# Who fetches which source rows in a four-layer graph kernel: more rows through ScalarE's queue, a layer's last 32 edges through SyncE's

## The edit

- Chunk 781, the last, joins the chunks that SyncE fetches row by row, 32 rows of it, in all four layers.
- ScalarE's rows a tile, by layer: two 32 (8 and 24) as before, but cut at other places; three 12, 8 and 12 instead of 8, 8 and 8; four 12, 4 and 8 instead of 8 and 8. The 4 of layer four stand ahead of the wait for the tile's output. Registers for up to 16 rows are loaded at once instead of 8. By the lists in the code, ScalarE fetches 11, 11 and 8 chunks in layers two, three and four, before 11, 8 and 5.
- In layer four the activations of the gates start when the first four of six column groups are done, and the bias matmul of the last MLP stage is issued ahead of the wait for its input.
- For the last tile alone, six matmuls whose result nobody reads stand ahead of the first MLP stage, and one ahead of the second.

```diff
-ROW_CHUNKS = list(range(ROWS_FROM, CHUNKS, ROWS_EVERY))
+ROW_CHUNKS = [*range(ROWS_FROM, CHUNKS, ROWS_EVERY), CHUNKS - 1]
-OWN_BLOCKS = {1: (1, 3), 2: (2, 1), 3: (1, 1)}
+OWN_ROWS = {1: (8, 24), 2: (12, 8, 12), 3: (12, 4, 8)}
-BLOCK = 8
+LOAD = 16
...
+def rows_in(m):
+    return LASTE if ROW_CHUNKS[m] == CHUNKS - 1 else P
...
                 for m in range(2):
                     i = pe.matmul(o, wih[:, m, g * P:(g + 1) * P], tT[:, q, m, :],
                                   start=(m == 0), stop=(m == 1))
+                if c == 3:
+                    i.then_inc(s_zin, 1)
             i.then_inc(s_z, 1)
...
         def pe_w3(pe, t):
+            pe.matmul(pE[0:TN, 0:D], ones[0:1, 0:TN], b3r[0:1, :], start=True, stop=False)
             pe.wait_ge(s_w2c, t + 1)
-            pe.matmul(pE[0:TN, 0:D], z12[:, 1, :], w3[:, :], start=True, stop=False)
-            pe.matmul(pE[0:TN, 0:D], ones[0:1, 0:TN], b3r[0:1, :], start=False, stop=True).then_inc(s_w3, 1)
+            pe.matmul(pE[0:TN, 0:D], z12[:, 1, :], w3[:, :], start=False, stop=True).then_inc(s_w3, 1)
...
         def act_gates(a, k, t):
-            a.wait_ge(s_z, k + 1)
+            a.wait_ge(s_zin, t + 1)
...
+                if c == 4:
+                    a.wait_ge(s_z, k + 1)
...
-                        for p0 in range(0, P, 16):
+                        skip = P - rows_in(m)
+                        for p0 in range(skip, P, 16):
...
+            def own_rows(L, t, place):
+                if L not in OWN_CHUNKS:
+                    return
...
+                at = t * sum(OWN_ROWS[L]) + sum(OWN_ROWS[L][:place])
+                end = min(at + OWN_ROWS[L][place], P * len(OWN_CHUNKS[L]))
+                if t == 0 and place == 0:
+                    all_stored(a, L)
+                while at < end:
                     m, p0 = at // P, at % P
+                    n = min(end - at, P - p0, LOAD)
+                    at += n
...
                         act_turned(a, L, k, q)
-                        rows_in_wait(L, t)
+                        own_rows(L, t, 0)
...
                             act_turned_h(a, t)
-                            rows_between(L, t)
+                            own_rows(L, t, 1)
                             ready(a, s_y2, t)
                             act_y1(a, t)
-                            rows_behind(L, t)
+                            own_rows(L, t, 2)
...
                             store_rows(a, H[L + 1], Hs[:, t * D:(t + 1) * D], t, stored(t))
-                            rows_behind(L, t)
+                            own_rows(L, t, 1)
...
                             act_w2(a, t)
+                            own_rows(L, t, 1)
                             a.wait_ge(s_new, k + 1)
                             store_rows(a, out, ot[:, q, :], t, stored(t))
-                            rows_behind(L, t)
+                            own_rows(L, t, 2)
...
                     for j, stage in stages(L, TILES - 1).items():
+                        if L == LAYERS:
+                            for _ in range({9: 6, 11: 1}.get(j, 0)):
+                                pe.matmul(pA[:, 256:512], ident[:, :], wih[:, 0, 0:D], start=True, stop=True)
                         stage()
```

More of the change, by code:

```diff
@@ L44 @@
 ROWS_EVERY, ROWS_FROM = 44, 70
-ROW_CHUNKS = list(range(ROWS_FROM, CHUNKS, ROWS_EVERY))
+ROW_CHUNKS = [*range(ROWS_FROM, CHUNKS, ROWS_EVERY), CHUNKS - 1]
 NRC = len(ROW_CHUNKS)
-OWN_BLOCKS = {1: (1, 3), 2: (2, 1), 3: (1, 1)}
+OWN_ROWS = {1: (8, 24), 2: (12, 8, 12), 3: (12, 4, 8)}
 OWN_SLOTS = {1: 4, 2: 2, 3: 2}
 OWN_SEMS = 4
-BLOCK = 8
+LOAD = 16
 def own_last(L, m):
-    return ((m + 1) * P // BLOCK - 1) // sum(OWN_BLOCKS[L])
+    return ((m + 1) * P - 1) // sum(OWN_ROWS[L])
 def own_begin(L, m):
-    return m * P // BLOCK // sum(OWN_BLOCKS[L])
+    return m * P // sum(OWN_ROWS[L])
 def own_chunks(L):
-    every = ceil(P / BLOCK / sum(OWN_BLOCKS[L]) * PER_TILE)
+    every = ceil(P / sum(OWN_ROWS[L]) * PER_TILE)
     for c0 in range(every, CHUNKS):
@@ L143, in row_count @@
 def row_count(L, m):
-    return sum(16 * P for i in range(L + 1) for r in range(NRC)
+    return sum(16 * rows_in(r) for i in range(L + 1) for r in range(NRC)
                if r % ROW_SEMS == m % ROW_SEMS and (i, r) <= (L, m))
@@ L164, in last_reader @@
     return max(t for t in range(TILES) if s_low(t) <= c)
-OWN_EVERY = {i: own_chunks(i)[0] for i in OWN_BLOCKS}
-OWN_CHUNKS = {i: own_chunks(i)[1] for i in OWN_BLOCKS}
+OWN_EVERY = {i: own_chunks(i)[0] for i in OWN_ROWS}
+OWN_CHUNKS = {i: own_chunks(i)[1] for i in OWN_ROWS}
 def by_rows(L):
@@ L388, in gnn @@
         s_z = sem("s_z")
+        s_zin = sem("s_zin")
         s_add = sem("s_add")
@@ L661, in _ @@
                             for u in range(16):
-                                sp.dma_start(ring[p0 + u:p0 + u + 1, at:at + D].bitcast(U8),
+                                sp.dma_start(ring[p0 - skip + u:p0 - skip + u + 1, at:at + D].bitcast(U8),
                                              flat[:, bass.ds(rows[u], 4 * D)])\
@@ L785, in _ @@
                 e0 = (ROWS_FROM + 1 - ROWS_EVERY) * P
-                a.dma_start(sidx_sp[:, k, :], of[e0:e0 + NRC * ROWS_EVERY * P]
+                a.dma_start(sidx_sp[NRC - 1:NRC, k, :], of[E - P:E].rearrange("(a e) -> a e", a=1))\
+                    .then_inc(s_sidx_in, 16)
+                a.dma_start(sidx_sp[0:NRC - 1, k, :], of[e0:e0 + (NRC - 1) * ROWS_EVERY * P]
                             .rearrange("(m c e) -> m c e", c=ROWS_EVERY, e=P)[:, ROWS_EVERY - 1, :])\
@@ L838, in units @@
                     unit_rows(u)
-            def own_rows(L, t, u0, u1):
+            def own_rows(L, t, place):
+                if L not in OWN_CHUNKS:
+                    return
                 nodes, table = (N, (x, H[1], H[2])[L]) if L < LAYERS else (2 * N, MSG)
                 flat = table.rearrange("(a n) d -> a (n d)", a=1).bitcast(U8)
-                for u in range(u0, u1):
-                    at = (t * sum(OWN_BLOCKS[L]) + u) * BLOCK
+                at = t * sum(OWN_ROWS[L]) + sum(OWN_ROWS[L][:place])
[3 more added lines that the diff above has]
+                while at < end:
                     m, p0 = at // P, at % P
-                    if m >= len(OWN_CHUNKS[L]):
-                        return
+                    n = min(end - at, P - p0, LOAD)
+                    at += n
                     at0 = own_at[L][m % OWN_SLOTS[L]]
@@ L851, in own_rows @@
                     _, rows = nc.values_load_multi_w_load_instructions(
-                        sidx_own[L][m:m + 1, L // LAYERS, p0:p0 + BLOCK], engines=(mybir.EngineType.Activation,),
+                        sidx_own[L][m:m + 1, L // LAYERS, p0:p0 + n], engines=(mybir.EngineType.Activation,),
                         min_val=0, max_val=(nodes - 1) * 4 * D,
                         skip_runtime_bounds_check_because="the indices of the edges' sources")
-                    for e in range(BLOCK):
+                    for e in range(n):
                         a.dma_start(scr[p0 + e:p0 + e + 1, at0:at0 + D].bitcast(U8),
                                     flat[:, bass.ds(rows[e], 4 * D)]).then_inc(s_own[m % OWN_SEMS], 16)
[L859 to L870, removed]
             general = flag_of(a)
@@ L1059, in _ @@
             step(v.tensor_scalar(slot_of, slot_of, R - 1, None, ALU.bitwise_and))
-            v.wait_ge(s_sidx_in, 96)
+            v.wait_ge(s_sidx_in, 128)
             for of in (sidx_sp, *(sidx_own[i] for i in OWN_CHUNKS if i == LAYERS)):
```

## The computation

```python
h = jnp.maximum(_layernorm(x), 0.0); h = h.at[0].set(mask_embed)
for i in range(3):                                   # layers one to three (L = 0, 1, 2)
    agg = segment_sum(h[src], dst, num_segments=N) / deg
    z = agg @ Wl[i] + b[i] + h @ Wr[i]
    z = (z - rmean[i]) * rsqrt(rvar[i] + EPS) * gamma[i] + beta[i]
    h = (relu(z) if i != 2 else z) + h
x = x + h;  h = jnp.maximum(_layernorm(x), 0.0)
msgs = where(rel == r, relu(relu(h[src] @ W[r].T + b[r]) @ W[r].T + b[r]), msgs)   # r = 0, 1
gates = segment_sum(msgs, dst, N) @ W_ih.T + b_ih + b_hh                # layer four (L = 3)
i, f, g, o = split(gates, 4)
hn = sigmoid(o) * tanh(sigmoid(i) * tanh(g))
x = x + relu(relu(hn @ W1.T + b1) @ W2.T + b2) @ W3.T + b3
```

## Baseline

| what | us |
|---|---|
| time, median of 3 (3830.8 to 3835.28) | 3834.51 |
| the profiled execution's own time | 3832.05 |
| its span | 3830.1 |
| GpSimd busy | 2876.9 (75%) |
| TensorE matmuls busy | 2985.6 (78%) |
| VectorE busy | 1367.9 (36%) |
| ScalarE busy | 887.4 (23%) |

### Its profile

One profiled execution on the slowest core, in us unless ns is written; L12 is line 12 of the kernel. 1 busy time (PEld: TensorE's weight loads), 2 busy tenths in 40 slices (PEclk: granted clock), 3 DMA queues, 4 the chain that ended last, 5 costly groups with the idle time before them and its releaser, 6 DMA issues.

```text
span 3830.1 us, 66912 instructions
## 1 busy us (share of the span) xinstructions
PE 2985.6 (78%) x12911; PEld 2238.1 (58%) x12911; DVE 1367.9 (36%) x3894; ACT 887.4 (23%) x2117; POOL 2876.9 (75%) x3052
## 2 busy tenths in 40 slices
PE   3667676666787777787788888989998878788787
PEld 2455565555565555555566666666666656566565
DVE  7787777767211211111122222222221222222221
ACT  4665555555100000000011111111111111111111
POOL 7777777777777777777777777777777777777775
PEclk7888888888878888888899999999998998999999
DMA  8444334444444444444444444444443444444443
GB/s 205 115 115 116 115 116 115 115 115 116 131 118 118 117 117 117 116 118 118 117 123 130 130 129 130 130 130 130 133 127 115 117 116 116 116 115 117 115 115 93
DMA packets 223352, 465.04 MB, mean 121 GB/s; under 512 B 70907, under 2 KB 119026, under 8 KB 222944
## 3 DMA queue, kind: packets, MB, share of 16 engines
q0 software_dynamic: 145728, 398.13, 36.3%
q10 hardware_dynamic: 50234, 44.73, 3.9%
q1 hardware_dynamic: 26982, 17.85, 1.9%
HBM read 428.44 MB, written 32.00 MB: 120 GB/s over the span
## 4 chain that ended last, share of the span: by engine, by line
POOL 72%; issue 23%; PE 2%; ACTq 1%; DVE 0%; DMA 0%; ACT 0%; POOLq 0%; DVEq 0%
POOL both L714 72%; PE ps L1439 1%; ACTq L856 1%; PE pB L474 1%; ACTq L891 0%; ACTq L851 0%; DMA both<-msg_dram,idx 0%; PE pB L475 0%; DVE ust L1123 0%; PE pB L507 0%; DMA idx_first<-in_src_dram 0%; PE ps L1406 0%; PE pA L467 0%; ACT tT L530 0%; ACT both L561 0%
## 5 line engine op out<-in xcount | busy, mean ns | idle before, releaser
L1439 PE MATMUL ps<-both,onehot 128*125 x7200 | 2017.8, 423 | 455.3 <-DMA both<-h_dram,idx 233.1
L1439 PEld LDWEIGHTS ps<-both,onehot 128*125 128x125 f32 x7200 | 1385.8, 206 | 923.4 <-issue 735.3
L714 POOL DMA_INDIRECT both<-h_dram,idx x1453 | 1373.7, 945 | 443.1 <-issue 442.5
L714 POOL DMA_INDIRECT both<-in_x_dram,idx x757 | 717.1, 947 | 230.8 <-issue 230.8
L714 POOL DMA_INDIRECT both<-msg_dram,idx x731 | 692.8, 948 | 223.0 <-issue 222.7
L1105 DVE SCALAR_TENSOR_TENSOR onehot<-dstf,bound,pI 128x2250 f32<-128x2250 f32 x200 | 511.6, 2558 | 41.8 <-issue 41.8
L530 ACT COPY tT<-pA 128x500 f32<-128x500 f32 (+1 forms) x200 | 104.0, 520 | 1479.0 <-PE pA L467 1199.4
L828 ACT ACTIVATE both<-both,usc 128x256 f32<-128x256 f32 x782 | 401.9, 588 | 28.7 <-DVE usc L1144 28.3
L585 DVE TENSOR_SCALAR aggn<-ps,rdeg 125x256 f32<-125x256 f32 x150 | 72.6, 484 | 808.5 <-PE ps L1439 806.8
L1123 DVE BATCH_NORM_STATS2 ust<-both 128x6 f32<-128x256 f32 x782 | 280.0, 412 | 148.4 <-DMA both<-in_x_dram,idx 98.9
L467 PE MATMUL pA<-ident,aggn 125*128 125x125 f32 x400 | 93.7, 323 | 273.6 <-DVE aggn L585 272.8
(11 more groups left out here) (172 smaller groups left out, 2103.4 us busy)
## 6 DMA issues: line engine op xcount, KB each, us to landing
both<-h_dram SPq DMA_DIRECT2D x4352, 1.0 KB
both<-h_dram ACTq DMA_DIRECT2D x2432, 1.0 KB
both<-in_x_dram SPq DMA_DIRECT2D x2176, 1.0 KB
both<-msg_dram SPq DMA_DIRECT2D x2176, 1.0 KB
both<-h_dram,idx POOLq DMA_INDIRECT x1453, 3.1
both<-in_x_dram,idx POOLq DMA_INDIRECT x757, 3.0
both<-msg_dram,idx POOLq DMA_INDIRECT x731, 3.7
h_dram<-Hs ACTq DMA_DIRECT2D x100, 112.0 KB
```

Source lines behind the costliest of these rows:

```text
L714: g.indirect_dma_start(ring[:, at:at + D], None, table, bass.IndirectOffsetOnAxis(idx[:, c:c + 1], 0))\
L1439: i = pe.matmul(ps[q][0:TN, 0:n], onehot[:, q, j, :], both[:, bass.ds(offs[j], n)], start=(j == 0 and (L == 0 or t >= HEADS)), stop=(j == ...
```

## Expected

GpSimd was taken to bound the kernel from first gather to last. From 3834.5 us, minus 11.3 for nine gathers, minus 2.0 for the tail, plus 1.0 for ScalarE's lag: 3822.2 us, between 3816 and 3831 in 8 of 10 cases.

## Measured

Change in run time: -0.18%.

The changed kernel takes 3825.72 us (median of 14 runs, 3821.09 to 3833.95) beside 3832.65 us before (14 runs, 3830.8 to 3835.28). The ratio is 0.9982, with a 95% interval of 0.9975 to 0.9989: 6.9 us faster. The profiled execution of the change took 3823.66 us, with a span of 3821.9 us, so the two traces differ by 8.2 us.

What follows compares the result with a forecast made beforehand.

Steps and rivals of the forecast that it cites:

- What bounds the kernel: Whole kernel: GpSimd bounds it from the first gather to the last, at 1.25 us a chunk, hardly ever waiting.
- The first layer's gather buys nothing, the other nine pay in full: Gathers taken off GpSimd: the one in layer one saves nothing, the nine in layers two to four save 11.3 us.
- The tail, 2.0 us, and nothing for the filler matmuls: After the last gather: earlier gate activations and the moved bias matmul save 2.0 us together, filler matmuls nothing.
- ScalarE's loop in layer three just fits, or runs 0.2 us a tile behind: Layer three: eight more fetches a tile cost 2.8 us plus some 0.4 us of register loads, against idle 1.1 and 1.7.
- The lag is mostly recovered before GpSimd needs the stores; 1 us is charged: End of layer three: fetching ends at tile 44, so most of ScalarE's lag should be recovered; 1 us is charged.
- The starting point: Time of the kernel before, from which the forecast's terms were subtracted: 3834.5 us.
- Layer four's gathers: Layer four: ScalarE takes 8 chunks instead of 5 and SyncE the last; four gathers fewer, 1.25 us each.
- The strongest way to the other side: Layer three: ScalarE's loop becomes 19.3 us against 18.8, GpSimd waits about 18 us, total about 3839 us; slower given 0.06.

## Review

### Why the prediction was right in direction and too large in size

At the end of layer three GpSimd starts its last gather of the layer, then 29 gathers that need only the messages of the first 48 of 50 tiles, and then the first gather that needs the layer's last message store. Without waiting that is 30 times 1.25 us, 37.5 us. The store lands 2.2 to 2.5 us behind its issue in the traces in which GpSimd waited for it. So GpSimd waits when the stretch from its last gather to the issue of the last store is over some 35 us (one trace each):

| kernel | last gather to issue of the last store, us | GpSimd's waits for message stores, beyond its usual gaps, us |
|---|---|---|
| before | 35.0 | 0 |
| the change | 38.9 | 3.9 |
| the change, layer three back at 24 rows a tile | 34.4 | 0 |
| the change, layer three's fetches ended four tiles earlier | 38.7 | 3.7 |
| the change, its 32 rows in places of 8, 8 and 16 | 73.3 | 38.4 |
| before, with layer three's 32 rows alone | 40.2 | 5.1 |
| the change once more, on another chip | 41.6 | 6.3 |

The kernel before stood exactly at the edge. The change's 3.9 us more have three parts: 1.25 us because the layer's last chunk is no longer a gather, 1.5 us of TensorE's lag (16.4 us from the gather of the last chunk but one to the last tile's turned rows, before 14.9), and 1.1 us in the last tile's stages, whose matmuls were busy 15.5 us instead of 14.5. Whether the last part comes from the change is not shown.

- **The main cause of the measured outcome.** The kernel is 6.9 us faster (ratio 0.9982) because GpSimd, which sets the pace at 1.25 us a gather, issues ten gathers less, and the tail is 2.5 to 3.5 us shorter; of the 12.5 us that the gathers are worth, over half (6.8 us) does not reach the last gather. The largest loss is at the end of layer three, where GpSimd waits 4.5 us, 3.9 more than its usual gaps, for message stores that were never in its way before.
- **What bounds the kernel.** Said: GpSimd, from the first gather to the last. Right for layers one, two and four. In layer three GpSimd still issues without a stop, but what stands behind it is paced by ScalarE, and that decides when the layer ends: TensorE's waits for gathered rows there fell from 80.4 to 14.7 us, and those for ScalarE rose from 8.3 to over 70.
- **The first layer's gather buys nothing, the other nine pay in full.** The first half is right. The first gather of layer two started at 967.44 us instead of 967.33, and the wait ahead of it grew from 4.1 to 6.1 us. The second half missed that layer three's last chunk is in the same place: before the change TensorE's last wait for a gather of that layer ended at 2841.89 us, 13.5 us ahead of the start of the layer's last gather.
- **The tail, 2.0 us, and nothing for the filler matmuls** (matmuls whose result nobody reads, put into waits of the last tile). Right in kind and low. With the edits of the tail alone the kernel took 3829.3 us instead of 3832.8 (ratio 0.999, 0.9981 to 0.9999). From the last sums to the issue of the last store 2.9 us went. In the last stages TensorE's granted clock was 0.69 before (3818.0 to 3826.6 us), so it stood at each of its two levels, 1.2 and 2.4 GHz, for part of the time; a wait of 3.3 us (3817.0 to 3820.3 us) came ahead. It was 1.00 after (3812 to 3818 us), with the fillers in that wait: the last weight matmul took 0.70 us instead of 1.19. The Trainium skill, "TensorE: Matmul & The Clock Gate", "Part 1: The HAM clock gate", says that the array's clock is gated to half when TensorE has been idle; by that rule fillers in a wait are worth having, and the trace agrees. The fillers were not tried by themselves.
- **ScalarE's loop in layer three just fits, or runs 0.2 us a tile behind.** Right in the mean: 19.00 us a tile against 18.81 before, though of the 6.3 us that this makes in 34 tiles some 4 fell in two tiles in which TensorE's granted clock was 0.92 and 0.85.
- **The lag is mostly recovered before GpSimd needs the stores; 1 us is charged. This is the step that failed.** The charge was 1 us and the loss 3.9. TensorE did not catch up: from 2764 us to the layer's end it never waited for a gather. And the step took the end of layer three to have slack, where there is none: before the change the gather that needs the last store already started 2.5 us behind the store's issue, and 2.5 us is what it takes after the change, where GpSimd waits for it. So a gather taken off in layer three pays only as far as the last tile's messages come earlier too, and they came 2.1 us earlier for six gathers off. With layer three put back to 24 rows, three gathers more, the kernel took 3823.0 us beside the change's 3825.7, and GpSimd did not wait for message stores. With layer three's part alone the ratio was 0.9997 (0.9988 to 1.0006). With the fetches stopped four tiles earlier it took 3823.3 us: TensorE met the gathers again in the last tile but one, where the rows it waited for landed 4.4 us behind the start of their gather instead of 2.8, and GpSimd still lost 3.7 us. Three extra chunks, worth 3.75 us by GpSimd's pace, bought about nothing, and perhaps cost 2 us.
- **The starting point.** The forecast time of 3822.2 us is 3.5 us from the measured one, though the gain was forecast 5.4 us too large: the three executions known then had a median 1.9 us above that of the fourteen, and that is luck.
- **Layer four's gathers.** Four fewer gathers saved 3.6 us there, not 5.0. Its gathers took 950 ns in the mean instead of 948, which over 727 of them is 1.5 us; with 24 rows in layer three it was 948 again. Why is open.
- **The strongest way to the other side** said that a lagging loop in layer three returns as a wait at the layer's end, 3839 us for 19.3 us a tile. The mechanism was right, and a small dose of it took part of the missing microseconds (1.5 of the 3.9 at the layer's end in this trace). The full dose was seen with the same 32 rows moved to places of 8, 8 and 16: 19.90 us a tile, one wait of 36.5 us, 3863.9 us.

### What to carry to other kernels

When work is moved off the engine that sets the pace, look first at the points where that engine waits for the others at a stage's end. If it arrives there just as the result does, faster issue in the stage buys nothing unless the end of the stage moves as well; the first layer (one gather off, nothing gained) and the third (three off, no gain beyond the interval) both show it. A trace gives the slack: how long behind the issue of the last store the first gather that needs it starts, beside the same stretch where the engine is seen to wait (2.5 us and 2.2 to 2.5 us here). Work put on an engine that also carries a chain of small dependent steps belongs in the steps' waits, sized to them: 32 rows in 12, 8 and 12 cost 0.2 us a tile, and in 8, 8 and 16 they cost 1.1.

### What the runs showed of the hardware

- A row of 1 KB fetched by its own DMA costs ScalarE 0.35 us of issue (4.16 us for 12, 5.34 us for 16), so a chunk of 128 is some 44 us of ScalarE for 1.25 us of GpSimd. The Trainium skill, "DMA: Bandwidth & Descriptors", section "Issuing engines are not separate DMA queues", says that another issuing engine saves only the sequencer's time to initiate a DMA. The traces agree: what was read from and written to HBM stayed at 120 GB/s over the span, before and after. That section calls the time to initiate usually small beside the DMA; with 32 DMAs of one row in a tile it adds up to 11 us of ScalarE's 19.
- With 24 rows and with 32 in layer three, TensorE's granted clock was 0.99 from 1950 to 2850 us. Between 2840 and 2850 us it was 0.83 in the kernel before and with the fetches stopped early, both behind waits for gathers of 1 to 2 us, and 1.00 in the change, where TensorE had no such wait. But it was 1.00 also in the change with 24 rows in layer three, behind waits of 1.3 and 1.2 us, so these traces do not show that a lag keeps the clock up. What it is worth: from the last of these waits to the last tile's turned rows it took 25.5 us at 1.00 and 27.1 us at 0.94.
- One and the same kernel took 3832.77 us on one chip and 3840.56 on another. Only ratios within a chip could be compared. The median gather of layers two and three was 946 ns in all traces but one, on either chip, and 949 ns in that one, on the second.
